# A new order for all steps of a four-layer vision tower with a selective scan

## The chip, the cores and the metric

The kernel runs on the 8 cores of one Trainium2 chip. Each core takes 8 of the 64 images and runs the same program; no core waits for another. The metric is the device time of the slowest core in microseconds (us). TensorE multiplies matrices; VectorE, ScalarE and GpSimd do the rest; SyncE issues most DMAs, ScalarE a few at the start. In the profile they are PE (its weight loads PEld), DVE, ACT, POOL and SP, and a name with q is the engine's queue.

## The reference

Every image is cut into 196 patches of 768 pixels, projected to 192 channels, and goes through four blocks, each added to its input:

```python
h = tok(x, W)                                # (64, 196, 192)
h = h + attn0(layernorm(h))                  # x + a decaying fast-weight memory, written by the first image
h = h + ffn0(layernorm(h))                   # 192 -> 768, gelu, -> 192
h = h + attn1(layernorm(h))                  # selective scan, below
h = h + ffn1(layernorm(h))                   # rms norm, 8-bit activations, ternary weights, silu gate, 192 -> 2 x 512 -> 192
# attn1: hidden, gate = split(x @ in_proj.T); hid = silu(conv4(hidden) + conv_b)
#        ts, Bm, Cm = split(hid @ x_proj.T); dt = softplus(ts @ dt_proj.T + b)
#        A = -exp(A_log)                     # (384, 16), the decay rates
#        state = exp(A * dt_t) * state + dt_t * Bm_t * hid_t      # 384 channels x 16 states, over 196 tokens
#        y_t = sum_n state * Cm_t;  out = ((y + hid * D) * silu(gate)) @ out_proj.T
```

## The kernel before

**Tiles.** The 8 images of a core are two groups g of 4. The tokens are seven tiles j of 28, taken in pairs p (the last pair has one tile). A step (name, g, p) works on 112 rows, one for each token of a tile in 4 images. For the scan, a group's tokens are cut in two chunks, so there are four chunks s; each has 3 blocks c of 128 channels and 16 states n: 48 units, 192 in all (i). One unit is exp on ScalarE into one of three PSUM banks (line 1067), the product dbu on VectorE (1328) or pdbu on GpSimd (1526), the scan on VectorE (1340), the product cmul on GpSimd (1537), and ssum on TensorE (819), which adds up over the states.

**Streams.** The work is a list of steps in streams: setup (the memory of the first image, then the matrices of the fast weights), quant (decay rates and ternary weights), front g p (tokens, first two blocks), mixer s (projections, convolution, dt), rows s (B and C broadcast to all partitions through DRAM), gate s, scan s c, back g p (out projection and the last block). The order of all 2151 steps is written out by hand: `AT` gives each step of each stream its place in one list, and `schedule()` sorts by it. Each engine's block walks the same list and emits the steps that are its own, with semaphore waits for what they read and for buffers that must come free. So an engine takes its steps strictly in the order of that list, and one that waits holds all behind it. `Plan` gives PSUM banks by the same order.

**The start.** SyncE issues the loads of the first image's patches, `wtok`, ident, `wk`, then xload 0 0, `wv`, `wg`, dec, `wq`, `wo`, xload 0 1, and the weights of the later stages. ScalarE issues mask, decp, waits for the patches, and then cw, cvec, b_dt and the three loads of the decay rates (rlog, rpick, rgath, line 900). x0tok (TensorE, 595) projects the first image; x0stats, x0aggr, x0eps (VectorE), x0rstd (GpSimd) and x0ln (VectorE, 1154 to 1167) normalize it; x0tr (TensorE, 602) and x0turn (ScalarE, 908) turn it; k0, v0 and gate (TensorE, 618) read that. The decay rates: ratepick (TensorE, 661) waits for rates_loaded; ratediag (VectorE, 1210); rategather (TensorE, 668); rate0 (ScalarE, 933), which the first exp needs. tok is line 678. cdiag (ScalarE, 1004) and qsum (ScalarE, 941) wait for the mixer's and the quantized block's weights. sigset (ScalarE, 905) is a sigmoid of one column that brings in the sigmoid's table; a table load is put in by the compiler wherever a function needs another table than the one before. qx is the conversion to bf16 on VectorE in the back streams (1410), peak5 line 1430.

The wait that the first steps meet, and the list that sets the order:

Of the kernel before, what the change touches and what calls it, by code (L numbers as in the profile page):

```python
# [185 lines left out]
def streams():  # L186
# [18 lines left out]
    back00=[812, 832, 1059, 846, 991, 1064, 1068, 1069, 1116, 1121, 1142, 1288, 1155, 1308, 1555, 1578, 1601, 1625, 1626, 1642, 1653, 1685, 1686, 1637, 1639, 1643, 1659, 1713, 1832, 1706, 1844, 1845, 2056, 1897, 1990, 2009, 2010, 2042, 2065, 2106],  # L205
    front01=[12, 56, 73, 80, 101, 102, 106, 107, 126, 127, 137, 138, 140, 142, 163, 164, 165, 168, 172, 173, 175, 176, 180, 184, 192, 190, 193, 191, 194, 208, 209, 214, 215, 216, 218, 219, 221, 224, 228],
    back01=[851, 858, 1124, 891, 998, 1143, 1146, 1147, 1164, 1195, 1203, 1292, 1224, 1346, 1577, 1600, 1602, 1715, 1716, 1730, 1773, 1781, 1977, 1782, 1787, 1794, 1826, 1860, 1985, 1837, 1991, 1992, 2057, 2001, 2002, 2030, 2043, 2044, 2099, 2139],
    front02=[132, 158, 160, 177, 179, 182, 183, 185, 206, 226, 243, 250, 251, 267, 268, 269, 275, 276, 282, 283, 302, 312, 313, 331, 338, 332, 339, 333, 340, 361, 366, 368, 369, 376, 378, 389, 391, 395, 428],
# [4 lines left out]
    back10=[1646, 1647, 1690, 1670, 1687, 1693, 1708, 1736, 1701, 1725, 1754, 1755, 1981, 1875, 1880, 1881, 1922, 1971, 1983, 1994, 2005, 2012, 2058, 1986, 1995, 1996, 2028, 2060, 2075, 2084, 2085, 2089, 2118, 2101, 2111, 2112, 2124, 2126, 2134, 2143],
    front11=[217, 301, 318, 329, 343, 344, 359, 385, 439, 497, 498, 600, 617, 635, 636, 652, 653, 662, 686, 697, 698, 702, 716, 717, 753, 743, 754, 756, 757, 781, 782, 814, 815, 826, 827, 859, 860, 870, 875],
    back11=[1648, 1660, 1902, 1671, 1688, 1906, 1907, 1928, 1918, 1921, 1929, 1961, 1982, 1962, 1974, 1978, 1984, 1987, 2006, 2007, 2052, 2061, 2082, 2029, 2031, 2050, 2066, 2070, 2083, 2086, 2088, 2091, 2127, 2104, 2113, 2114, 2125, 2130, 2142, 2148],
    front12=[396, 530, 543, 602, 845, 857, 882, 949, 967, 1075, 1077, 1081, 1090, 1095, 1120, 1123, 1152, 1159, 1160, 1170, 1175, 1179, 1187, 1200, 1207, 1202, 1208, 1212, 1214, 1235, 1236, 1245, 1246, 1249, 1253, 1290, 1314, 1383, 1384],
# [1426 lines left out]
```

## Time and profile before

| | us |
|---|---|
| median of 3 runs | 469.65 (469.56 to 469.97) |
| the profiled execution | 470.97 |
| its span on core 4, the slowest | 469.2 |
| spans of cores 0 to 3 | 466.1, 465.5, 466.5, 462.0 |
| spans of cores 5 to 7 | 466.3, 465.1, 463.1 |
| busy on core 4: PE, DVE, ACT, POOL | 402.2, 370.1, 333.7, 313.1 |
| scan 0 starts, scan 191 starts (core 4) | 135.4, 428.0 |

The span runs from the first to the last instruction of a core; some 1.8 us lie around it. Times in rows count from the start of the span, on core 4 unless a row says otherwise. A matmul of f32 shows as two instructions. "Idle before" is how long an engine stood still right before an instruction, and the arrow names what it waited for.

### The profile page before, as it was taken

What the parts mean: (1) busy time and instruction counts of PE and PEld (TensorE: products, weight loads), DVE (VectorE), ACT (ScalarE), POOL (GpSimd) and SP (SyncE); (2) the same over time, 40 slices, a digit from 0 to 9 for tenths busy, and PEclk for the clock granted to TensorE, in tenths of its full rate; (3) what the DMA queues carried; (4) which work ended last, traced back from release to release, by engine and by line L of the source; (5) the groups of instructions that cost most, each with busy time, mean ns of one, the idle gap of its engine ahead of it and who ended that gap; (6) DMA issues with size and microseconds to landing.
All of it is one profiled execution on the core that took longest, in us unless ns stands there. A gap on an engine that the chain in (4) does not pass through costs nothing. (4 is left out here: it accounts for less than half of the span.)

```text
span 469.2 us, 7869 instructions; the slowest of 8 cores (462.0 to 469.2 us)
## 1 busy us (share of the span) xinstructions
PE 402.2 (86%) x2379; PEld 332.2 (71%) x2379; DVE 370.1 (79%) x719; ACT 333.7 (71%) x779; POOL 313.1 (67%) x427
## 2 busy tenths in 40 slices
PE   7029999999999999999999989999975976567675
PEld 6019899996789888899866669877744844354545
DVE  0012463443767999999999999999999999999996
ACT  0102345324599879998988997899985888979775
POOL 0000001201157899999999997999997999989962
PEclk9758999999999999999999997999986797658956
DMA  7894010202199000288000696000049500000003
GB/s 220 226 216 109 1 32 0 60 0 60 55 267 294 30 1 0 90 190 196 3 1 2 203 243 188 2 0 1 1 115 222 138 2 0 1 1 1 2 15 88
DMA packets 18267, 38.44 MB, mean 82 GB/s; under 512 B 3649, under 2 KB 13537, under 8 KB 18130
## 3 DMA queue, kind: packets, MB, share of 16 engines
q1 hardware_dynamic: 16498, 37.73, 30.7%
q10 hardware_dynamic: 1728, 0.21, 0.4%
q8 instruction: 19, 0.31, 0.3%
q14 instruction: 22, 0.18, 0.1%
HBM read 36.53 MB, written 1.40 MB: 81 GB/s over the span
## 5 line engine op out<-in xcount | busy, mean ns | idle before, releaser
L1537 POOL TENSOR_TENSOR ssm_mem<-ssm_mem 128x448 f32<-128x448 f32 (+1 forms) x192 | 177.6, 953 | 10.4 <-DVE ssm_mem L1340 9.3
L1340 DVE TENSOR_TENSOR_SCAN ssm_mem<-bank,ssm_mem 128x452 f32<-128x452 f32 (+1 forms) x192 | 176.8, 962 | 5.5 <-ACT bank L1067 3.0
L819 PE MATMUL bank<-ident,ssm_mem 128*112 128x128 f32 (+1 forms) x672 | 106.9, 299 | 14.1 <-POOL ssm_mem L1537 11.0
L1067 ACT ACTIVATE bank<-ssm_mem,amat 128x448 f32<-128x448 f32 (+1 forms) x192 | 107.5, 579 | 7.8 <-DVE ssm_mem L1340 7.0
L819 PEld LDWEIGHTS bank<-ident,ssm_mem 128*112 128x112 f32 (+1 forms) x672 | 83.2, 147 | 36.5 <-POOL ssm_mem L1537 20.1
L1328 DVE TENSOR_TENSOR ssm_mem<-bank,ssm_mem 128x448 f32<-128x448 f32 (+1 forms) x144 | 75.1, 549 | 2.9 <-ACT ssm_mem L1039 1.8
L1526 POOL TENSOR_TENSOR ssm_mem<-ssm_mem 128x448 f32<-128x448 f32 (+1 forms) x48 | 48.9, 1021 | 6.1 <-PE bank L819 6.1
L728 PE MATMUL bank<-xT,wfi 96*128 96x224 f32 (+1 forms) x192 | 35.3, 336 | 0.2
L1067 ACT ACT_TABLE_LOAD x24 | 30.8, 1283 | 4.9 <-DVE bank L1317 4.5
L1483 POOL TENSOR_TENSOR small<-small,nhalf 112x2 f32<-112x2 f32 x6 | 4.2, 693 | 44.9 <-DVE small L1261 44.9
L728 PEld LDWEIGHTS bank<-xT,wfi 96*128 96x128 f32 x192 | 32.6, 192 | 0.9 <-DVE ssm_mem L1346 0.5
L678 PE MATMUL bank<-wtok,front_mem 128*112 128x192 f32 x168 | 31.4, 340 | 0.0
L1496 POOL TENSOR_TENSOR h<-h,xln 112x384 f32<-112x384 f32 (+1 forms) x8 | 7.2, 899 | 35.1 <-DVE xln L1294 35.1
L678 PEld LDWEIGHTS bank<-wtok,front_mem 128*112 128x112 f32 x168 | 28.4, 185 | 1.6 <-issue 1.3
L738 PE MATMUL bank<-wfo,front_mem 128*112 128x192 f32 x168 | 29.1, 328 | 0.2 <-ACT front_mem L984 0.2
L738 PEld LDWEIGHTS bank<-wfo,front_mem 128*112 128x112 f32 x168 | 27.2, 178 | 0.5 <-ACT front_mem L984 0.4
L1210 DVE TENSOR_TENSOR ssm_mem<-bank,ssm_mem 128x768 f32<-128x768 f32 x1 | 1.0, 957 | 30.1 <-PE bank L661 30.1
L1088 ACT ACTIVATE ssm_mem<-ssm_mem 128x4 f32<-128x4 f32 x96 | 17.5, 199 | 7.7 <-DVE ssm_mem L1340 7.4
L1471 POOL TENSOR_TENSOR ssm_mem<-ssm_mem,nhalf 98x2 f32<-98x2 f32 x1 | 0.7, 713 | 33.3 <-DVE ssm_mem L1163 33.3
L866 PE MATMUL bank<-qwi,front_mem 96*112 96x512 bf16 x56 | 19.7, 490 | 2.2 <-DVE small_b L1395 1.3
L961 ACT ACTIVATE xT<-bank 96x448 f32<-96x448 f32 (+1 forms) x24 | 11.5, 487 | 11.0 <-PE bank L580 10.9
L750 PE MATMUL bank<-xT,winp 96*128 96x448 f32 (+1 forms) x48 | 17.5, 497 | 1.6 <-ACT ssm_mem L1053 1.0
(177 smaller groups left out, 801.4 us busy)
## 6 DMA issues: line engine op xcount, KB each, us to landing
ssm_mem<-rows_scratch SPq DMA_DIRECT2D x15, 896.0 KB, 13.0
ssm_mem<-rows_scratch SPq DMA_DIRECT2D x16, 672.0 KB, 7.3
front_mem<-in_xt SPq DMA_DIRECT2D x6, 672.0 KB, 6.9
out_tiles<-h SPq DMA_DIRECT2D x6, 168.0 KB, 2.1
ssm_mem<-in_q_in SPq DMA_DIRECT2D x1, 768.0 KB, 16.2
front_mem<-in_xt SPq DMA_DIRECT2D x2, 336.0 KB, 9.8
ssm_mem<-in_x0t SPq DMA_DIRECT2D x2, 294.0 KB, 4.8
wtok<-in_w_tok SPq DMA_DIRECT2D x2, 288.0 KB, 5.9
```

What stands on the lines that cost most here:

```text
L678: mm = pe.matmul(ps(name, g, p)[0:TT, (j - a) * D:(j - a + 1) * D], xst[:, 2 * (p % 2) + j - a, k, :], wtok[:, k, :], start=k == 0, stop=k ...
L728: mm = pe.matmul(ps(name, g, p, k)[:, m * w:(m + 1) * w], wfi[0:kk, e, hc * 128:(hc + 1) * 128], xT[0:kk, e, a * TT:b * TT], start=e == 0, ...
L738: mm = pe.matmul(ps(name, g, p)[0:TT, (j - a) * D:(j - a + 1) * D], gT[:, hc, (j - a) * TT:(j - a + 1) * TT], wfo[:, hc, :], start=hc == 0 ...
L750: mm = pe.matmul(ps(name, s, c)[:, 0:width(s)], winp[:, e, I + c * 128:I + (c + 1) * 128], xT[0:DH, e, a * TT:b * TT], start=e == 0, stop= ...
L819: mm = pe.matmul(bank[0:rows, YBANK, q * 128:(q + 1) * 128], st[:, i % STBUF, at:at + rows], ident[:], start=n == q == 0, stop=n == N - 1 ...
L866: mm = pe.matmul(ps(name, g, j, half)[0:TT, :], qT[:, e, j * TT:(j + 1) * TT], qwi[:, e, half * FH:(half + 1) * FH], start=e == 0, stop=e ...
L1067: act.activation(carried(ps(name, i), s)[:, :, 1:], images(dt[:, c, :], s), ACT.Exp, scale=amat[:, c, n:n + 1]).then_inc(sems[name], 1)
L1088: act.activation(carry[:, i % UNITS, :], carried(st[:, i % STBUF, :], s)[:, :, LEN[0]], ACT.Copy).then_inc(sems[name], 1)
L1328: dve.tensor_tensor(carried(st[:, i % STBUF, :], s)[:, :, 1:], images(bank[:, UBANK, :], s), images(bc[:, 0, n, :], s), ALU.mult).then_inc ...
L1340: dve.tensor_tensor_scan(st[:, i % STBUF, 0:n], bank[:, i % RATES, 0:n], st[:, i % STBUF, 0:n], 0.0, ALU.mult, ALU.add).then_inc(sems[name ...
L1526: pool.tensor_tensor(carried(st[:, i % STBUF, :], s)[:, :, 1:], images(us, s), images(bc[:, 0, n, :], s), ALU.mult).then_inc(sems[name], 1)
L1537: pool.tensor_tensor(part, part, images(bc[:, 1, n, :], s), ALU.mult).then_inc(sems[name], 1)
```

## The change

Every number in `AT` is made anew; no step is added, taken away or altered, and no other line is touched. Of the streams that the start consists of (the others change in the same way):

```diff
--- before.py
+++ after.py
@@ -197,50 +197,50 @@
...
 AT = dict(
-    setup=[0, 2, 1, 134, 3, 7, 8, 9, 14, 15, 16, 18, 19, 30, 32, 21, 23, 26, 25, 27, 31, 44, 22, 24, 33, 20, 34, 40, 42, 36, 39, 41, 49, 43, 46, 45, 51, 48, 54, 47, 52, 55, 69, 50, 58, 65, 70, 53, 59, 66, 71, 61, 62, 67, 74, 72, 76, 68, 75, 77, 81, 85, 78, 82, 86, 104, 114, 79, 87, 91, 83, 88, 92, 115, 117, 84, 90, 95, 89, 93, 96, 116, 130, 94, 98, 103, 97, 99, 105, 124, 131, 108, 111, 121, 110, 112, 122, 129, 133, 113, 119, 123, 118, 120, 128, 135, 136, 197, 198, 232, 227, 262, 264],
-    quant=[4, 5, 6, 10, 150, 151, 152, 153, 169, 181, 189, 203, 204, 252, 253, 261],
-    spread=[280, 286, 290, 291, 292, 293, 314, 316],
-    cdiag=[154, 156, 157],
...
-    front00=[11, 13, 17, 28, 29, 35, 37, 38, 63, 64, 109, 125, 139, 141, 143, 144, 145, 146, 147, 148, 149, 159, 162, 166, 167, 170, 174, 178, 186, 187, 188, 195, 196, 199, 200, 201, 202, 205, 207],
...
-    mixer0=[231, 236, 241, 254, 229, 237, 242, 255, 230, 235, 245, 256, 258, 259, 260, 272, 273, 274, 279, 288, 289],
-    rows0=[265, 266, 296, 297, 341, 342, 349],
...
+    setup=[3, 2, 4, 11, 5, 7, 8, 9, 10, 12, 13, 14, 17, 18, 32, 19, 21, 23, 27, 28, 31, 33, 20, 22, 29, 26, 30, 34, 42, 35, 38, 39, 43, 55, 56, 40, 44, 59, 62, 41, 45, 60, 66, 46, 47, 61, 68, 48, 49, 63, 69, 50, 51, 64, 70, 52, 53, 65, 71, 74, 80, 81, 75, 82, 85, 111, 114, 77, 83, 86, 79, 84, 87, 112, 125, 88, 89, 90, 91, 92, 95, 123, 127, 93, 94, 100, 96, 99, 101, 128, 129, 102, 105, 107, 103, 106, 118, 130, 131, 104, 108, 119, 109, 110, 121, 134, 135, 216, 232, 235, 259, 260, 261],
+    quant=[148, 183, 184, 222, 115, 146, 147, 179, 182, 185, 186, 198, 199, 221, 226, 233],
+    spread=[281, 285, 282, 286, 283, 295, 287, 310],
+    cdiag=[73, 113, 160],
...
+    front00=[0, 6, 15, 16, 24, 25, 36, 37, 54, 58, 126, 133, 138, 140, 141, 144, 145, 149, 150, 151, 152, 153, 154, 165, 169, 166, 175, 172, 176, 177, 178, 193, 194, 195, 196, 197, 200, 201, 205],
...
+    mixer0=[225, 236, 237, 243, 223, 238, 239, 247, 224, 229, 248, 252, 257, 258, 306, 265, 270, 268, 272, 269, 276],
+    rows0=[318, 319, 323, 353, 396, 415, 452],
...
 )
```

Places of some steps in the list, before and after:

| step | engine | before | after |
|---|---|---|---|
| x0tok | TensorE | 3 | 5 |
| ratepick | TensorE | 4 | 148 |
| ratediag | VectorE | 5 | 183 |
| rategather | TensorE | 6 | 184 |
| rate0 | ScalarE | 10 | 222 |
| tok 0 0 0, tok 0 0 1 | TensorE | 13, 17 | 6, 15 |
| x0tr, x0turn | TensorE, ScalarE | 16, 18 | 13, 14 |
| sigset | ScalarE | 134 | 11 |
| first of k0, v0, gate | TensorE | 20 | 18 |
| amask 7 (a 7), cdiag 0 | ScalarE | 72 (a), 154 | 52 (a), 73 |
| qsum 0 | ScalarE | 150 | 115 |
| xload 1 2, save 0 | SyncE | 396, 260 | 245, 306 |
| tsm 0 | TensorE | 258 | 257 |
| brow0 0, exp 0 | ScalarE | 286, 304 | 285, 284 |
| scan 0, scan 191 | VectorE | 306, 1957 | 302, 1953 |
| qx 0 0, qx 1 0 | VectorE | 1555, 1880 | 1414, 1935 |

## Rows read from the trace of the kernel before

**Rows 1.** Page, part 2: busy tenths of the 40 slices of the span.

```profile
PE   7029999999999999999999989999975976567675
...
DVE  0012463443767999999999999999999999999996
```

**Rows 2.** Busy time by stretch: each engine (instructions), TensorE clock, DMA share, GB/s.

```profile
12.70:17.40 4.70, 0.04 (x1) 0.00 (x0) 0.00 (x0) 0.30 (x1) 0.00 (x0) 1.00 0.69 167
17.40:37.90 20.50, 5.09 (x43) 4.79 (x44) 3.37 (x9) 1.44 (x3) 0.71 (x1) 0.50 1.04 231
37.90:130.00 92.10, 92.09 (x584) 82.27 (x582) 43.01 (x128) 39.91 (x95) 10.65 (x20) 1.00 0.13 39
130.00:430.00 300.00, 267.95 (x1539) 214.92 (x1539) 288.70 (x495) 264.29 (x632) 276.33 (x344) 0.91 0.32 85
430.00:469.20 39.20, 27.22 (x178) 21.33 (x176) 34.07 (x85) 27.79 (x53) 25.03 (x56) 0.72 0.11 32
149.10:153.20 4.10, 4.10 (x31) 4.10 (x30) 3.40 (x8) 3.22 (x9) 3.18 (x5) 0.81 0.89 243
```

**Rows 3.** Timeline of the start: start, us, engine, line, operation, count, idle before.

```profile
3.08 0.47 SPq L514 DMA_DIRECT2D ssm_mem<-in_w_key  x1
...
4.06 0.74 SPq L514 DMA_DIRECT2D ssm_mem<-in_w_value  x1
...
13.53 5.05 SPq L514 DMA_DIRECT2D wdt<-in_w_dt  x1
...
17.10 1.28 ACT L933 ACT_TABLE_LOAD   x1 [17.10 <-issue]
...
31.66 0.28 PE L661 MATMUL bank<-ident,ssm_mem 16*128 16x16 f32 x1 [18.91 <-DMA ssm_mem<-in_gather_c]
...
32.96 0.62 DVE L1154 BATCH_NORM_STATS2 ssm_mem<-bank 98x6 f32<-98x192 f32 x2
...
33.09 1.85 PE L668 MATMUL bank<-ssm_mem 128*32 128x48 f32 x32 [1.15 <-DVE ssm_mem L1210]
...
34.87 3.69 PE L678 MATMUL bank<-wtok,front_mem 128*112 128x192 f32 x12
...
34.90 0.86 DVE L1167 TENSOR_SCALAR ssm_mem<-bank,ssm_mem 98x192 f32<-98x192 f32 x2 [0.83 <-POOL ssm_mem L1471]
...
38.74 2.13 PE L678 MATMUL bank<-wtok,front_mem 128*112 128x192 f32 x12
38.94 0.49 ACT L908 ACTIVATE ssm_mem<-bank 96x392 f32<-96x392 f32 x1 [3.47 <-PE bank L602]
...
40.70 8.13 PE L618 MATMUL bank<-ssm_mem 96*128 96x196 f32 x48
```

**Rows 4.** DMA issues: count, KB of one, median us from issue to landing.

```profile
ssm_mem<-in_w_key SPq DMA_DIRECT2D x1, 384.0 KB, 7.8
ssm_mem<-in_w_value SPq DMA_DIRECT2D x1, 384.0 KB, 9.8
...
wdt<-in_w_dt SPq DMA_DIRECT2D x1, 72.0 KB, 19.0
```

**Rows 5.** Page, part 5: the scans, busy and mean, idle before and its releaser.

```profile
L1340 DVE TENSOR_TENSOR_SCAN ssm_mem<-bank,ssm_mem 128x452 f32<-128x452 f32 (+1 forms) x192 | 176.8, 962 | 5.5 <-ACT bank L1067 3.0
```

**Rows 6.** Groups by line and shape: the wide conversions to bf16 (qx).

```profile
L1410 DVE TENSOR_SCALAR front_mem<-front_mem 112x384 bf16<-112x384 f32 x6 | 9.1, 1524 | 0.0
```

**Rows 7.** Timeline at the border of two chunks, around two conversions.

```profile
353.83 3.09 POOL L1537 TENSOR_TENSOR ssm_mem<-ssm_mem 128x448 f32<-128x448 f32 x3
...
355.00 4.07 DVE L1410 TENSOR_SCALAR front_mem<-front_mem 112x384 bf16<-112x384 f32 x1
...
360.32 0.34 DVE L1410 TENSOR_SCALAR front_mem<-front_mem 112x384 bf16<-112x384 f32 x1
```

**Rows 8.** Groups by line and shape: peak5.

```profile
L1430 DVE TENSOR_REDUCE small_b<-front_mem 112x1 f32<-112x512 f32 x14 | 9.2, 673 | 0.0
```

**Rows 9.** Line 618 on core 0: duration ns min/median/max, first and last start.

```profile
L618 PE MATMUL bank<-ssm_mem x48: 327/329/332, 38.3 to 46.1; 96*128 96x196 f32 x48
```

More of the change, by code:

```diff
@@ new lines @@
+    front01=[1, 67, 72, 78, 116, 117, 120, 122, 124, 132, 136, 137, 139, 143, 155, 156, 157, 158, 159, 163, 164, 170, 171, 173, 180, 174, 187, 181, 188, 191, 192, 206, 207, 208, 210, 211, 213, 214, 215],
+    back01=[851, 852, 1096, 899, 986, 1097, 1102, 1174, 1154, 1194, 1195, 1275, 1657, 1551, 1565, 1724, 1741, 1767, 1778, 1784, 1806, 1823, 1984, 1807, 1808, 1836, 1858, 1968, 1985, 1943, 1989, 2008, 2068, 2016, 2033, 2042, 2056, 2086, 2124, 2125],
+    front02=[57, 142, 161, 162, 167, 168, 189, 209, 212, 219, 230, 249, 255, 262, 263, 264, 266, 267, 275, 288, 294, 305, 307, 327, 336, 328, 337, 335, 345, 352, 359, 360, 369, 370, 379, 384, 399, 400, 411],
@@ new lines @@
+    back02=[1309, 1310, 1437, 1311, 1369, 1451, 1469, 1498, 1468, 1481, 1499, 1603, 1658, 1731, 1805, 1809, 1838, 1898, 1899, 1900, 1962, 1981, 2000, 1928, 1929, 1965, 1978, 2001, 2002, 2009, 2010, 2014, 2073, 2017, 2054, 2055, 2057, 2087, 2128, 2134],
+    front03=[76, 202, 204, 217, 218, 220, 231, 240, 241, 250, 251, 256, 277, 278, 280, 289, 290, 297, 303, 308, 344, 366, 367, 376, 385, 390, 387, 392, 397, 398, 406, 407, 424, 434, 435, 436, 441],
+    back03=[1312, 1519, 1351, 1430, 1543, 1594, 1617, 1607, 1616, 1665, 1781, 1863, 1794, 1819, 1883, 1889, 1946, 1963, 1987, 1988, 2019, 2065, 2025, 2071, 2074, 2103, 2075, 2099, 2100, 2107, 2117, 2133, 2135],
@@ new lines @@
+    front10=[190, 203, 234, 279, 301, 338, 361, 372, 408, 409, 423, 425, 438, 439, 454, 474, 511, 522, 533, 534, 553, 611, 612, 659, 662, 660, 668, 670, 673, 688, 689, 723, 776, 780, 781, 822, 835, 847, 861],
+    back10=[1618, 1642, 1709, 1652, 1672, 1714, 1803, 1816, 1779, 1804, 1820, 1842, 1971, 1869, 1935, 1936, 1937, 1979, 1991, 2003, 2005, 2062, 2066, 1980, 1996, 2004, 2006, 2063, 2072, 2082, 2085, 2089, 2104, 2095, 2106, 2113, 2118, 2121, 2137, 2147],
+    front11=[242, 292, 309, 316, 317, 354, 368, 386, 442, 478, 507, 584, 595, 631, 637, 655, 656, 657, 669, 701, 703, 705, 714, 715, 759, 760, 761, 762, 763, 795, 796, 799, 803, 824, 825, 850, 855, 856, 862],
@@ new lines @@
+    mixer1=[462, 471, 501, 531, 463, 472, 520, 535, 486, 489, 570, 579, 599, 600, 601, 614, 619, 633, 615, 620, 821, 802, 804, 881],
+    rows1=[624, 646, 671, 680, 716, 717, 718, 867],
+    gate1=[1023, 1046, 1044, 1048, 1047, 1049],
+    scan10=[702, 728, 727, 713, 731, 729, 732, 754, 767, 725, 722, 736, 730, 739, 755, 770, 726, 741, 737, 735, 747, 765, 771, 742, 738, 744, 753, 766, 782, 743, 746, 748, 756, 769, 805, 751, 757, 750, 758, 785, 808, 773, 764, 768, 784, 786, 809, 774, 787, 772, 789, 792, 812, 790, 788, 779, 791, 793, 814, 797, 794, 783, 798, 807, 815, 806, 801, 816, 829, 831, 845, 810, 823, 818, 832, 863, 866, 811, 828, 819, 833, 868, 873, 813, 830, 820, 838, 869, 876, 834, 837, 817, 839, 870, 880, 848, 857, 827, 859, 871, 894, 896, 999, 1000, 1135, 1268],
```

61 lines of the change are left out of this document (24 added, 37 removed).

## The prediction

> **What bounds the kernel now.** I read the page's slices first, then the busy time of the big stretches, then the start instruction by instruction. In the slices [rows 1] the reader sees four parts. TensorE stands nearly still in the second and third slice; then it is full from about 40 us on, while VectorE has little to do; from the fourteenth slice VectorE fills up and stays full to the last slice but a few; the end is a tail. In stretches [rows 2]: from 37.9 to 130 us TensorE is busy 92.09 of 92.10 us and bounds the kernel, VectorE 43.01; from 130 to 430 VectorE is busy 288.70 of 300, GpSimd 276.33, ScalarE 264.29, so VectorE bounds there; in the last 39.2 us VectorE has 34.07. So time is to be had in three places: the hole at the start (all of it, since TensorE is the bound right behind it), at most 11.3 us of VectorE's idle time in the scans, some 5 in the tail. Reordering alone takes no work away from a full engine.
>
> **The hole.** x0tok ends at 12.75; then TensorE waits 18.91 us, to 31.66, for the load of `rgath`, the last of three loads that the decay rates need [rows 3]. The wait is that of ratepick, which stands at 4, right behind x0tok at 3, in an engine that takes its steps in order; tok, x0tr, k0 and all else queue behind it. VectorE waits in ratediag (at 5), ahead of x0stats, for the same load, and ScalarE in rate0 (at 10). When it lands at 31.66, the rest of the start follows: ratepick, ratediag, rategather 33.09 to 34.94, first tok 3.69, x0tr, x0turn, second tok 2.13, and at 40.70 the first of the 48 matmuls of k0, v0 and gate (call this K). From K on TensorE has no gap.
>
> **The change part by part.** *Head.* ratepick goes to 148, ratediag and rategather to 183 and 184, rate0 to 222. K then hangs on three chains, read from [rows 3, 4]. (a) TensorE: x0tok ends 12.75; the first xload lies in the queue between w_key (issued 3.08, landed after 7.8, 10.9) and w_value (4.06, landed after 9.8, 13.9), so about 13 to 14; tok takes 2.13 at full clock, x0tr 0.5, the second tok 2.13: 18.4. (b) VectorE and GpSimd: from x0stats to the end of x0ln took 32.96 to 35.76, 2.8 us; from 12.75 this is 15.6, so x0tr is ready early. (c) ScalarE: its own DMA issues end at 17.10, then a table load of 1.28, sigset 0.2 (moved from 134 to 11, which takes over the load that gsig needed), x0turn 0.5: 19.1. The last chain is (c), so K starts at about 19.3 instead of 40.70: **-21.4**. What is late next is ScalarE's string of issues, not a load: the weights of k0 have landed at 10.9, of v0 and gate by about 17.
>
> *What comes back.* ratepick and rategather now stand in the stretch where TensorE is full: 0.28 + 1.85 = **+2.1** [rows 3]. Their loads are by then landed for long, and the wait of rategather on ratediag (1.15 us before) lies behind ten steps. Net -19.3 at the first scan's inputs, as all other TensorE work ahead of them is the same.
>
> *Waits brought forward.* cdiag 0 goes from 154 to 73 and waits on ScalarE for the mixer weights, of which w_dt lands last, at 13.5 + 19.0 = 32.5 [rows 4]. It stands behind amask 7: K at 19.3, 8.1 us for K, nine a and b steps at about 0.5, so ScalarE comes there at about 32. Queued behind it are embed and arow, which TensorE feeds only after all b steps and two tok, at about 39. Between 0 and 1.5 us of wait, hidden; nothing in the sum. qsum goes to 115, reached at about 48, its loads land by 40. xload 1 2 goes ahead of save 0 and the rows on SyncE; it waits for a tok that TensorE runs some 9 us ahead of tsm, so it doesn't hold save back; its transfer could push the first rows by 0 to 2 us, in which GpSimd waits for scans anyway: 0.
>
> *First scan.* Over all scans VectorE idled 5.5 us right before one, 3.0 of it for exp [rows 5]. exp 0 stood behind brow0 0 to 2, norm2 and a table load; now (304 to 284) it is ahead of brow0 and u. Between 0 and one table load, -1.3; I take half: **-0.7**.
>
> *Scans.* Counting the steps between scan 0 and scan 191 in both orders, with durations from the trace, VectorE has the same work (319.4 us of spans with overlap) in both; the milestones in between differ by at most 4.3 us and come back. ScalarE gets two more changes of table (55 for 53), 2.6 us at 1.28 each [rows 3], on an engine with 35 us idle there. 0 in the sum, between -5 and +5 for gaps opened and closed, from VectorE's 11.3 idle.
>
> *Conversions.* The wide conversions to bf16 (qx) take 9.1 us in six [rows 6], the longest 4.07 and the shortest 0.34 [rows 7]; the long one begins within a run of GpSimd multiplies that follow each other without a gap, and outlasts it; the short one has no GpSimd step beside it. Four of the six lie among the scans in both orders, 8.0 us in sum here. qx 0 0 moves from the border of two chunks (1555) to behind scan 127 (1414). GpSimd is 92% busy in the scans. All four at the shortest: -6.6; all at the longest: +8.3. I take 0, as the neighbours on GpSimd stay steps of the same kind.
>
> *Tail.* Behind scan 191 VectorE gets two more peak5 (0.67 each, [rows 8]) and two small steps and loses a ysum: about +1.0 of work, with 5 us idle there. **+0.5**.
>
> Sum: -21.4 + 2.1 - 0.7 + 0.5 = -19.5. The profiled execution was 470.97 us (span 469.2 and 1.8 around it), 1.3 above the median 469.65. So a like one gives 451.5, and the median **450.2**. The slowest core: core 4 has 469.2 - 40.7 = 428.5 behind K; core 0, whose K was at 38.3, 466.1 - 38.3 = 427.8 [rows 9]. Both get K near 19, so core 4's gain is not lost to another core by more than 0.7 us.
>
> **The rivals.**
> *Half clock.* The granted clock was 1.00 up to 17.4 us, 0.50 from 17.4 to 37.9 [rows 2], which is 6 us after work had come back. If the clock falls in the thinner stretch from 12.7 to 19.3 and stays so for as long, 18.6 us run at half; a tok takes 3.69 there against 2.13, so 18.6 holds 10.7 of full-clock work: +7.9, **458**. Against: TensorE has no hole over 1 us left. 9%.
> *Slower.* The same mechanism over the whole full stretch: each us of work at half costs 0.73 more, so from 27 us of work (47 us of time) on it eats the 19.5, and the kernel is slower; up to the end of the setup's matmuls and the first two hid groups, 32 us, it gives about **473**. Against: once at 1.00 it stayed there through the 92 us of rows 2. 2%.
> *Limited clock.* For 4 us about 149 core 4 had 0.81 [rows 2]. If that holds for the whole TensorE stretch of 96 us, it takes 0.73 x 0.23 = 17% more, 16 us: **466**. Against: the 92 us at 1.00 of the same rows, with all eight cores at the same work. 2%.
> The Trainium skill (TensorE: Matmul & The Clock Gate, "Seeing it yourself") says that once three cores of a die run dense matmuls, the clock is held at 13/16 while the load lasts; by that rule the sum would be the 466 of this rival, by the rows it is 450.2. The trace does not agree with it here: it shows 92 us of dense work at full clock, and the lower level for 4 us only.
> *Scans improve too.* Conversions fall into gaps and the waits for exp go: -6, **444**. For: the order is laid with other costs. Against: order takes no work from VectorE. 13%.
> *Scans get worse.* The three PSUM banks of exp leave VectorE idle more often, or conversions hit longer runs: +8, **458**; it would need 0.1 us more at every scan to become slower than before. 7%, of which 1% beyond that point.
> *The change does nothing*, as another early wait takes the hole's place (an unseen one in ScalarE's or VectorE's first steps): 469. 1%.
>
> **How the numbers follow.** The forecast, 450.2 with 446.5 to 454 around it, has 66%. Range: 444 to 457, which leaves out the far half of the clock rivals and a little below: about 2 in 10. Faster by over 0.2% (0.9 us, about what a measurement of this kernel can tell from no change): 0.96; within: 0.01; slower: 0.03.
>
> **What would show it.** Right: ratepick without idle time ahead of it; K near 19 on all cores; tsm of the first chunk near 102 (121.6 before), scan 0 near 115.4, scan 191 near 408.5, the same distance between them (293). Clock 1.00 between 12.7 and 38. Wrong: K above 21 (another early wait), a stretch of 0.50 after 17 us, wide conversions in sum far from 9.1 us, VectorE idle in the scans far from 11 us, a tail other than 39 us.

## The result, and the profile after

The changed kernel takes **450.80 us** (median of four runs, 448.92 to 451.69), the kernel before beside it 469.81: ratio **0.9586**, 95% interval 0.9550 to 0.9623. A second set of four runs gave 449.17 and 0.9553 (0.9520 to 0.9587). The profiled execution is 448.92, its slowest core (core 2) spans 447.1, and the eight cores span 442.6 to 447.1.

The page's slices of the changed kernel, against [rows 1]:

```profile
PE   7899999999999999999999999988887777667575
...
DVE  0245553562899999999999979998998998998996
...
PEclk9999999999999999999999979999966968678768
```

The hole in the second and third slice is gone, and TensorE is full from the third slice on. VectorE fills up in the eleventh slice, not in the fourteenth. Busy time by stretch on core 2, with the columns of [rows 2]: the new start, the stretch from the first projection matmul to the first scan, the scans, the tail.

```profile
12.50:19.00 6.50, 4.54 (x29) 4.16 (x28) 2.60 (x8) 1.86 (x4) 0.72 (x1) 1.00 0.84 212
19.00:111.00 92.00, 91.94 (x609) 81.81 (x609) 44.81 (x127) 41.80 (x100) 12.86 (x21) 1.00 0.38 94
111.00:405.70 294.70, 265.58 (x1528) 213.51 (x1528) 280.01 (x494) 262.20 (x625) 275.10 (x344) 0.91 0.31 83
405.70:447.10 41.40, 26.29 (x177) 19.33 (x175) 36.41 (x89) 31.19 (x56) 26.34 (x56) 0.79 0.10 30
```

TensorE is the bound up to the first scan as before, now for 92 us from 19 on, and all of it at full clock. The timeline of the start on core 2, against [rows 3]:

```profile
12.57 0.63 DVE L1154 BATCH_NORM_STATS2 ssm_mem<-bank 98x6 f32<-98x192 f32 x2 [10.61 <-PE bank L595]
...
13.64 2.21 PE L678 MATMUL bank<-wtok,front_mem 128*112 128x192 f32 x12 [1.11 <-DMA front_mem<-in_xt]
...
15.68 0.50 PE L602 MATMUL bank<-ident,ssm_mem 98*96 98x98 f32 x4
...
16.02 2.13 PE L678 MATMUL bank<-wtok,front_mem 128*112 128x192 f32 x12
16.64 0.46 ACTq L900 DMA_DIRECT2D ssm_mem<-in_gather_c  x1
17.13 1.28 ACT L905 ACT_TABLE_LOAD   x1 [17.13 <-issue]
...
18.53 0.47 ACT L908 ACTIVATE ssm_mem<-bank 96x392 f32<-96x392 f32 x1
...
19.06 1.26 PE L618 MATMUL bank<-ssm_mem 96*128 96x196 f32 x6 [0.91 <-ACT ssm_mem L908]
```

K is 19.06 here, and it hangs on ScalarE: its last DMA issue, the table load, x0turn. TensorE waits 0.91 us for it. K on the other cores (duration of one matmul, first and last start; core 1, the earliest, and core 5, the latest):

```profile
L618 PE MATMUL bank<-ssm_mem x48: 327/329/332, 17.9 to 25.7; 96*128 96x196 f32 x48
...
L618 PE MATMUL bank<-ssm_mem x48: 328/329/332, 19.8 to 27.6; 96*128 96x196 f32 x48
```

The page's group of the scans, for [rows 5]:

```profile
L1340 DVE TENSOR_TENSOR_SCAN ssm_mem<-bank,ssm_mem 128x452 f32<-128x452 f32 (+1 forms) x192 | 178.1, 970 | 5.8 <-ACT bank L1067 3.6
```

The wide conversions on core 2, for [rows 6]:

```profile
L1410 DVE TENSOR_SCALAR front_mem<-front_mem 112x384 bf16<-112x384 f32 x6 | 3.7, 614 | 0.0
```

The scans' durations and their first and last start on core 2:

```profile
L1340 DVE TENSOR_TENSOR_SCAN ssm_mem<-bank,ssm_mem x192: 832/968/1107, 113.4 to 404.3; 128x452 f32<-128x452 f32 x96, 128x340 f32<-128x340 f32 x96
```

Most of the reading below goes by one table. For every kernel it takes from each core's timeline the start of the first instruction of L618 (K), of scans 0, 96, 144 and 191 (the first, 97th, 145th and last of L1340) and the end, and gives the mean over the eight cores in us. In the kernels with an added table of positions the same code stands 3 to 58 lines further down: the scans are L1343 in e11 and L1398 in e6.

| kernel | K | to scan 0 | to 96 | to 144 | to 191 | to the end | sum | median run | ratio, 95% |
|---|---|---|---|---|---|---|---|---|---|
| before | 39.8 | 94.7 | 142.5 | 80.3 | 66.9 | 41.3 | 465.5 | 469.81 | |
| after | 18.6 | 94.2 | 141.5 | 80.4 | 67.5 | 42.8 | 445.0 | 450.80 | 0.9550 to 0.9623 |
| after_again | 18.6 | 94.4 | 141.5 | 80.1 | 67.6 | 42.8 | 445.1 | 449.17 | 0.9520 to 0.9587 |
| e1_rates_late | 19.3 | 97.1 | 142.2 | 79.7 | 66.8 | 41.3 | 446.4 | 450.55 | 0.9540 to 0.9651 |
| e2_rates_first | 40.6 | 93.7 | 141.5 | 80.8 | 67.4 | 42.8 | 466.7 | 473.06 | 1.0015 to 1.0088 |
| e3_new_head_old_rest | 18.8 | 94.4 | 143.0 | 79.1 | 66.1 | 40.9 | 442.2 | 448.23 | 0.9484 to 0.9601 |
| e5_new_to_last_scan | 19.1 | 94.2 | 141.5 | 80.3 | 67.6 | 47.6 | 450.4 | 455.72 | 0.9631 to 0.9761 |
| e6_conversion_later | 18.6 | 94.2 | 143.0 | 79.4 | 69.0 | 41.0 | 445.3 | 450.17 | 0.9546 to 0.9615 |
| e7_early_loads_old_order | 19.6 | 94.7 | 142.2 | 79.4 | 66.2 | 41.1 | 443.3 | 448.13 | 0.9486 to 0.9590 |
| e8_early_loads_new_order | 21.8 | 96.2 | 141.9 | 80.0 | 67.1 | 42.8 | 449.7 | 453.98 | 0.9635 to 0.9692 |
| e9_new_to_scan96 | 18.9 | 94.2 | 141.5 | 80.4 | 66.2 | 40.6 | 441.9 | 447.40 | 0.9474 to 0.9549 |
| e10_new_to_scan144 | 19.4 | 94.4 | 141.5 | 80.4 | 67.4 | 40.8 | 443.9 | 449.81 | 0.9504 to 0.9588 |
| e11_rates_in_the_gap | 21.6 | 96.1 | 141.9 | 80.6 | 67.5 | 42.8 | 450.4 | 454.45 | 0.9623 to 0.9685 |
| e12_rate0_too | 21.1 | 93.7 | 141.8 | 79.3 | 66.8 | 42.8 | 445.5 | 451.74 | 0.9529 to 0.9598 |

The gain of the mean core is 465.5 - 445.0 = 20.5 us, and K alone gives 21.2 of it. The stretch from K to scan 0 is alike on all cores of a kernel to 0.1 us where the clock stays at full speed, so 0.3 us is a difference there. From scan 96 on the cores of one kernel differ by up to 5 us in one column, with stretches of half clock near 256 us on some of them and with the conversions, so a mean of these columns is good to about half a microsecond.

### The profile page after: what moved, and what is told of

It is laid out like the page before. It is cut to its first block and busy times, and to the rows that moved or that the text cites. A ratio compares the mean times of both kernels' runs of the same rounds, so it can differ in the third digit from the quotient of the medians.

```text
span 447.1 us, 7874 instructions; the slowest of 8 cores (442.6 to 447.1 us)
## 1 busy us (share of the span) xinstructions
PE 397.9 (89%) x2379; PEld 327.5 (73%) x2379; DVE 364.8 (82%) x719; ACT 337.1 (75%) x781; POOL 315.4 (71%) x427
## 5 line engine op out<-in xcount | busy, mean ns | idle before, releaser
L1340 DVE TENSOR_TENSOR_SCAN ssm_mem<-bank,ssm_mem 128x452 f32<-128x452 f32 (+1 forms) x192 | 178.1, 970 | 5.8 <-ACT bank L1067 3.6
L819 PE MATMUL bank<-ident,ssm_mem 128*112 128x128 f32 (+1 forms) x672 | 106.3, 300 | 19.6 <-POOL ssm_mem L1537 18.4
L1328 DVE TENSOR_TENSOR ssm_mem<-bank,ssm_mem 128x448 f32<-128x448 f32 (+1 forms) x144 | 76.0, 556 | 4.8 <-PE bank L819 3.2
L1526 POOL TENSOR_TENSOR ssm_mem<-ssm_mem 128x448 f32<-128x448 f32 (+1 forms) x48 | 48.7, 1016 | 9.1 <-PE bank L819 6.3
L1483 POOL TENSOR_TENSOR small<-small,nhalf 112x2 f32<-112x2 f32 x6 | 5.8, 967 | 49.9 <-DVE small L1261 49.9
L678 PE MATMUL bank<-wtok,front_mem 128*112 128x192 f32 x168 | 29.5, 327 | 1.1 <-DMA front_mem<-in_xt 1.1
L678 PEld LDWEIGHTS bank<-wtok,front_mem 128*112 128x112 f32 x168 | 27.0, 177 | 2.5 <-DMA front_mem<-in_xt 1.4
L961 ACT ACTIVATE xT<-bank 96x448 f32<-96x448 f32 (+1 forms) x24 | 11.6, 483 | 18.7 <-PE bank L580 18.6
L767 PE MATMUL bank<-xT,winp 96*128 96x448 f32 (+1 forms) x48 | 17.7, 497 | 0.0
L750 PE MATMUL bank<-xT,winp 96*128 96x448 f32 (+1 forms) x48 | 17.4, 495 | 0.0
L841 PE MATMUL bank<-wop,ssm_mem 128*112 128x192 f32 x84 | 16.3, 345 | 1.2 <-ACT front_mem L1112 0.8
```

Source lines behind the costliest of these rows:

```text
L678: mm = pe.matmul(ps(name, g, p)[0:TT, (j - a) * D:(j - a + 1) * D], xst[:, 2 * (p % 2) + j - a, k, :], wtok[:, k, :], start=k == 0, stop=k ...
L767: mm = pe.matmul(to, winp[:, e, c * 128:(c + 1) * 128], tile_columns(e, a, b), start=e == 0, stop=e == 1)
L819: mm = pe.matmul(bank[0:rows, YBANK, q * 128:(q + 1) * 128], st[:, i % STBUF, at:at + rows], ident[:], start=n == q == 0, stop=n == N - 1 ...
L1328: dve.tensor_tensor(carried(st[:, i % STBUF, :], s)[:, :, 1:], images(bank[:, UBANK, :], s), images(bc[:, 0, n, :], s), ALU.mult).then_inc ...
L1340: dve.tensor_tensor_scan(st[:, i % STBUF, 0:n], bank[:, i % RATES, 0:n], st[:, i % STBUF, 0:n], 0.0, ALU.mult, ALU.add).then_inc(sems[name ...
L1526: pool.tensor_tensor(carried(st[:, i % STBUF, :], s)[:, :, 1:], images(us, s), images(bc[:, 0, n, :], s), ALU.mult).then_inc(sems[name], 1)
```

## The experiments

**The rate steps alone.** The kernel before, with only its four rate steps moved to the places that the changed kernel gives them; and the changed kernel with only these four moved back to the head. A small table overrides the positions:

```diff
+MOVED = {('ratepick',): 152.1, ('ratediag',): 169.1, ('rategather',): 191.1, ('rate0',): 225.1}   # on before
+MOVED = {('ratepick',): 5.1, ('ratediag',): 5.2, ('rategather',): 5.3, ('rate0',): 5.4}           # on after
-    placed = [(at, n, step) for ...
+    placed = [(MOVED.get(step, at), n, step) for ...
```

> The kernel before, with only the four steps of the decay rates moved: ratepick behind qtot (152), ratediag behind qfloor, rategather behind the third hid of pair 1, rate0 ahead of the first tap. All else in the old order. If the wait of ratepick is the whole cause: K (the first matmul of k0, v0 and gate) falls from 38 to 42 us to about 19, the stretch from K to scan 0 grows by about 2 us for the two TensorE steps (94.7 to 96.7), the scans and the tail stay, so 469.8 - 21 + 2 = 450.8, the same as the new order within 1.5 us. If the new order as a whole carries the gain, K falls less or the stretch behind it loses it again: 455 to 465.

> The new order, with the four steps of the decay rates put back right behind x0tok. If the wait is the whole cause: K back at 38 to 42 us, the stretch behind it 2 us shorter (94.2 to 92), so 450.8 + 21.2 - 2.1 = 470, the same as before within 1.5 us. If the rest of the new order gains by itself, it stays clearly under 469: 455 to 465.

Measured: 450.55 and 473.06 us. Four steps of some two thousand make the whole gain (ratio 0.9596 against 0.9586), and the new order without them is 0.1 to 0.9% slower than the kernel before. So the gain is the hole's, and the rest of the new order brings nothing of it.

The pair also prices the steps in their late places: 97.1 - 94.7 = 2.4 us from K to scan 0 in the old order, 94.2 - 93.7 = 0.5 in the new one. The timeline of the first of the two kernels on core 0 shows the 2.4: the gather takes 1.1 us of TensorE, and a table load for rate0 makes TensorE wait as well.

```profile
77.56 1.13 PE L671 MATMUL bank<-ssm_mem 128*32 128x48 f32 x32
...
87.27 1.28 ACT L936 ACT_TABLE_LOAD   x1
...
89.10 0.30 PE L642 MATMUL bank<-ident,front_mem 96*112 96x96 f32 x1 [0.98 <-ACT amat L938]
```

Step by step against the kernel before, ratepick adds 0.25, rategather 1.0 and rate0 1.2. On core 4 of the changed kernel the same gather (L668 at 75.94) and the same table load stand in other company:

```profile
75.94 1.13 PE L668 MATMUL bank<-ssm_mem 128*32 128x48 f32 x32
...
86.69 1.28 ACT L933 ACT_TABLE_LOAD   x1
```

No TensorE wait follows the table load, and the gather moves the next ffn matmuls by 0.3 only.

**Where the rest of the order is better or worse.** Both tables of positions in one kernel, the new one up to a scan and the old one behind it:

```diff
+    head, rest = ordered(AT_NEW), ordered(AT)
+    head = head[:head.index(('scan', 0)) + 1]      # ('scan', 191) in the second
+    return head + [step for step in rest if step not in head]
```

> The new order up to scan 0, then the old order of all steps that are left. From the cores' means of the two traces: K to scan 0 as in the new order, scan 0 at 112.8; scans 289.7 (old) in place of 289.4 (new); behind scan 191 41.3 (old) in place of 42.8 (new). If the phases add up: 450.8 + 0.3 - 1.5 = 449.6. If the old rest relied on what the old head had finished early, 452 or more.

> The new order up to scan 191, then the old order of the steps that are left. The stretch behind scan 191 took 42.8 us on average of the cores in the new order, 41.3 in the old. If the sequence of the tail's steps costs the 1.5 us: 449.3. If it is the work that the new order leaves for the tail (two more peak5, two small steps), it stays: 450.8, within 0.5.

Measured: 448.23 and 455.72 us. The new head with the old rest is no slower than the changed kernel, 2.8 us less for the mean core: 1.3 less from scan 96 to 144, 1.4 less from there to 191, 1.9 less in the tail, and 1.5 more from scan 0 to 96. The second missed both expectations. Its tail is 47.6 us, 4.8 longer than with the new tail behind the same scans. VectorE's waits in it on core 6 (total, times, longest):

```profile
DVE front_mem L1475 <- ACT front_mem L1167: 4.7, 3, 3.6
DVE ssm_mem L1395 <- ACT bank L1122: 1.2, 1, 1.2
```

VectorE idles 10.7 us behind scan 191 there, 5.0 in the changed kernel. The old tail is fit to what the old scans leave over. Behind the new scans it lets VectorE wait for sgl (L1167), which the new tail does not. A tail can't be judged apart from the order ahead of it.

**One conversion later.** On e3's kernel, qx 1 0 with its transposes and copy back moved from behind scan 182 to behind dbu 188:

```diff
+MOVED = {('qx', 1, 0): 1926.1, ('qt', 1, 0): 1926.2, ('qturn', 1, 0): 1926.3}
```

> The order of the third run (the changed kernel's steps up to the first scan, the kernel before's behind it), with one conversion of the tail, qx 1 0 with its transposes and its copy back, moved from behind scan 182 to behind dbu 188, the place that the changed kernel gives it. In the kernel before, with the old place, this conversion takes 2.6 us on every core beside back to back GpSimd steps; in the changed kernel 0.35 to 1.3. If VectorE is what ends last there, as the two cores of the third run on which it happened to be short say (64.3 us from scan 144 to scan 191 there, 66.7 on the others), the stretch loses 1.7 us on all cores and the time is about 446.5. The rival: what the conversion no longer holds up is held up elsewhere, or the waiting moves with it, and the time stays near 448.2 (or above, if the later copy back lets TensorE wait).

Measured: 450.17 us, 1.9 above e3, and 3.1 more for the mean core. The conversion did become short, 0.36 us (2.63 in e3's kernel on the same core), and scan 182 started 2.5 us earlier, counted from scan 144. But scans 144 to 191 took 69.0 instead of 66.1. The waits on core 0 between 392 and 401 us say why (in this kernel the transposes are L916, the conversion L1468, qturn L1159, ssum L877):

```profile
ACT front_mem L1159 <- PE bank L916: 4.5, 1, 4.5
PE bank L916 <- DVE front_mem L1468: 4.4, 1, 4.4
POOL ssm_mem L1584 <- PE bank L877: 4.1, 1, 4.1
DVE ssm_mem L1386 <- PE bank L877: 3.1, 1, 3.1
```

TensorE was ahead. It stood 4.4 us in the transposes (L916) until VectorE came to the conversion (L1468), ScalarE's qturn stood behind it, and GpSimd and VectorE waited for the matmuls queued behind the transposes. The rival held, in its second form: the place that makes the conversion cheap is dear for the engine that reads it.

**The hole without any reordering.** The kernel before, the three rate loads issued ahead of the masks on ScalarE's queue:

```diff
+            for dst, src in ((rlog, a_log), (rpick, pick_c[R:R + N, 0]), (rgath, gather_c)):
+                act.dma_start(dst, src).then_inc(rates_loaded, 16)
             for dst, src in ((mask[:], mask_c), (decp[:], decp_c)):
 ...
-            for dst, src in ((rlog, a_log), (rpick, pick_c[R:R + N, 0]), (rgath, gather_c)):
-                act.dma_start(dst, src).then_inc(rates_loaded, 16)
```

> The kernel before with one edit: the three loads of the decay rates are the first that ScalarE issues, ahead of the masks, where they were the last; no step of the order is moved. If the hole of 20 us at the head is the landing of these loads and nothing in the position of the steps, it goes: the first matmul of the projections starts near 20 us instead of 40, the stretch to the first scan stays at 94.7 and the time is about 449.5 to 450.5. The rival: the rate steps, a matmul and the GpSimd gather among them, hold TensorE and VectorE up where they stand, or the masks and the input's loads land later for it; then the first matmul starts well behind 20 us, and the time lies between 452 and 470 by so much.

Measured: **448.13 us**, ratio 0.9538. It moves no step and is at least as fast as the changed kernel beside it on the same chip (449.17). TensorE's timeline of it on core 2:

```profile
11.95 0.23 PE L661 MATMUL bank<-ident,ssm_mem 16*128 16x16 f32 x1
13.34 1.13 PE L668 MATMUL bank<-ssm_mem 128*32 128x48 f32 x32 [1.16 <-DVE ssm_mem L1210]
14.59 2.21 PE L678 MATMUL bank<-wtok,front_mem 128*112 128x192 f32 x12
16.63 0.50 PE L602 MATMUL bank<-ident,ssm_mem 98*96 98x98 f32 x4
```

The pick has no wait, and the gather (on TensorE, not on GpSimd as my expectation has it) lies in the time in which TensorE would wait for the first tokens' load anyway (1.11 us in the changed kernel). So neither the place of the steps nor that of the loads is the fault alone: steps moved behind the loads (e1) and loads moved ahead of the steps (e7) both take the hole away, and the second needs no new order.

**The same in the new order.** The changed kernel with the early loads; first with ratepick at 5.1, ratediag at 12.1, rategather at 15.1; then with ratediag at 9.7, rategather at 9.8 and tok 0 0 0 behind it at 9.9; then with rate0 at 10.5 too:

```diff
+MOVED = {('ratepick',): 5.1, ('ratediag',): 12.1, ('rategather',): 15.1}
+MOVED = {('ratepick',): 5.1, ('ratediag',): 9.7, ('rategather',): 9.8, ('tok', 0, 0, 0): 9.9}
+MOVED = {('ratepick',): 5.1, ('ratediag',): 9.7, ('rategather',): 9.8, ('tok', 0, 0, 0): 9.9, ('rate0',): 10.5}
```

> The changed kernel with the loads of the rates issued first and three of the four rate steps back at the head (the pick at position 5, the diagonal at 12, the gather at 15); the fourth, rate0, stays. If these steps cost about 0.5 us where the changed kernel has them, as the second run says (94.2 us against 93.7 from the first projection matmul to the first scan), and nothing at the head, the time is 450.4, not to be told from 450.8. By my forecast's price for them, 2.1, it would be 448.7. If the three loads ahead of the others delay what ScalarE issues for the first transposes, the head grows by what the issues take, about 0.2 us each, and the time is 451.4.

> The changed kernel once more, beside the three others on the same chip: 450.8 us, with 448.9 to 451.7 by its four runs so far. It is the mark for the comparison with the first and the third of this group.

> The run with the early loads in the new order came out 4 us slow: its gather of the rates stood behind the second matmul group of the projections' input, where nothing hides its 1.1 us, and TensorE stood idle for 3 us before the input's landing and then ran at half clock on six of eight cores. Here the pick and the gather stand ahead of the first matmul group on the transposed input, in that idle time, as in the run with the old order, and the diagonal behind x0eps on VectorE. If that is the cause, the first matmul of the projections starts at 18.5 to 19.6 us, five or more cores are without half clock there, and the stretch to the first scan is 93.7 to 94.2: 449 to 450.5. The rival: the loads ahead of the others, or the new order with the rates out of its middle, cost the 2 us in the stretch to the first scan by themselves (96.2 on every core there); then it stays at 96.2 and the time is near 452.

> The run before, with one step more at the head: rate0, ScalarE's reading of the gathered rates, at position 10.5 where it stood at 222. There, as in the other run with early loads in the changed order, it left the gather's result in bank 3 of TensorE's results from 15 us to 90 us, so that the groups a, b and m went round four banks instead of five; that is my new account of the 96.1 us from the first projection matmul to the first scan on every core of both runs, where the changed kernel takes 94.2. If it holds, the stretch is back at 93.7 to 94.2, the first matmul of the projections starts near 19.5, and the time is 449 to 451. The rival: the early loads or the order without rates in its middle cost it, whatever the banks; then the stretch stays at 96.1 and the time at 454.5. A third cost could come at the head: two table loads of ScalarE stand ahead of x0turn again (exp and sigmoid, 1.28 us each), which puts the first matmul later by as much as 1.3 us where ScalarE is what ends last.

Measured: 453.98, 454.45 and 451.74 us, the changed kernel 449.17. The first two missed in time, and K to scan 0 came to 96.2 and 96.1 us on every core, 2 above the changed kernel's, where removing steps from this stretch should have shortened it. Placing the gather in the idle time (e11) changed nothing in it, so that guess of mine fell. (Half clock at the head of e8 is on five cores, not on six as my expectation for e11 has it.) What both kernels share is that rate0, which reads the gather's result, stayed at 222. The plan gives that result one of the five banks of TensorE's results that the setup goes round, and it is held until it is read: in e11 the groups a, b and m get banks 0, 1, 2 and 4 only, in e12 all five. The groups a and b of TensorE (64 matmuls) on core 4 in the changed kernel, then a, b and m in e11 and in e12:

```profile
L629 PE MATMUL bank<-ssm_mem 64*96 64x196 f32 x64 | 7.1, 335 | 0.0
```

```profile
L632 PE MATMUL bank<-ssm_mem 64*96 64x196 f32 x64 | 8.4, 338 | 0.1
L652 PE MATMUL bank<-front_mem,ssm_mem 112*96 112x192 f32 x48 | 8.4, 329 | 0.6 <-DVE front_mem L1204 0.6
```

```profile
L632 PE MATMUL bank<-ssm_mem 64*96 64x196 f32 x64 | 7.1, 335 | 0.0
L652 PE MATMUL bank<-front_mem,ssm_mem 112*96 112x192 f32 x48 | 8.1, 326 | 0.0
```

With rate0 at the head the stretch is 93.7 on all eight cores: 2.4 us for one bank held. The theory of the held bank, written before the run, gave 93.7 to 94.2. The run moves rate0's own work too, but that is no rival for the 2 us: the changed kernel has rate0 at 222 as well and takes 94.2. And the time lies where the banks are short, 1.3 us in a and b and 0.9 in m. The 93.7 is also that of e2, so the rate steps cost 0.5 in the changed kernel, twice measured. What e12 gains there it gives back at K, 21.1 in the mean where 19.5 was expected, so that its time missed the expected 449 to 451 (K was 19.5 to 20.6 on the cores that kept full clock, core 4's a 19.8, with TensorE waiting 1.95 us for ratediag ahead of the gather). In the three places tried, the new order's head is no better with the rate steps in it.

**The best joint.** The new order up to scan 96, or up to scan 144, and the old one behind (the diff of e3 with `('scan', 96)` and `('scan', 144)`):

> The changed kernel's order up to scan 96, the kernel before's behind it. By the means over the cores so far, the changed order is the better one up to there (18.6 + 94.2 + 141.5 = 254.3 us to scan 96; the third run, with the old order behind the first scan, 18.8 + 94.4 + 143.0 = 256.2), and the old one is the better behind it (79.1 + 66.1 + 40.9 = 186.1; the changed kernel 80.4 + 67.5 + 42.8 = 190.7). If the stretches add up, the mean core ends at 440.4, 1.8 before the third run's, and the time is about 446.5. The rival: the joint costs, as it did at the last scan in the run that changed over there (4.8 us), since the old order finds other steps put off than it was made for; then the time is 448 to 452, and the stretch from scan 96 to 144 is longer than 80.3.

> The same with the change over at scan 144. If the stretches add up: 254.3 + 80.4 + 66.1 + 40.9 = 441.7 for the mean core, about 447.7 for the time, and the stretch from scan 144 to 191 about 66 instead of 67.5. The rival, that the joint costs because the steps put off differ, gives more than 68 there or more than 42 behind the last scan, and 449 to 453. Together with the run that changes over at scan 96 it tells whether the changed order's surplus of 4.6 us behind scan 96 belongs to its tail or to what its earlier part leaves for the tail to do.

Measured: **447.40** and 449.81 us. The first has the lowest median of the study (ratio 0.9512, 0.9474 to 0.9549), some half a per cent below the changed kernel by its two sets; the interval of the second set overlaps with it, and so do those of e3 and e7, from which it can't be told apart. It gained where the table said (141.5 up to scan 96, 40.6 in the tail), and lost 1.3 against e3 between scans 96 and 144, so that the mean core ends at 441.9 instead of the 440.4 expected; VectorE idles 3.4 us there, 1.5 in e3. So the time lies between the forecast and the rival (a joint that costs); why it costs was not followed up. With the joint at 144, scans 144 to 191 take 67.4, between the two expectations, and the tail is 40.8, so the 42.8 of the changed kernel is its own tail's and not a debt of its scans. e5 showed that this holds only as long as the old order gets its last scans to prepare that tail.

## Why the prediction was right, and where it was not

*Time and sign*: 450.2 predicted, 450.80 and 449.17 measured, within 444 to 457. The medians moved by 19.0 us, the mean core of the two profiled executions by 20.5: the sum of -19.5 stands between them. Milestones of core 2: the copy behind the first tsm 102.2 (102 predicted), scan 0 at 113.4 (115.4), scan 191 at 404.3 (408.5).

*K*: predicted 40.70 to 19.3, -21.4. Measured 39.8 to 18.6 in the mean, **-21.2**. Chain (c) as worked out ended last on core 2, to 0.1 us (x0turn 18.53 to 19.00). On the seven other cores x0turn was done before TensorE came to K (on cores 3, 6 and 7 ScalarE's issues ended by 15 us), and TensorE's own chain (a) set K, at 17.9 to 18.6 where the clock was full (on core 7 with 0.3 us in it of a wait for chain (b), for x0ln). So "what is late next is ScalarE's string of issues" held for one core of eight. e7 confirms that the landing made all of the hole, e1 that the four steps are all of the gain.

*The rate steps come back*: predicted +2.1; measured **+0.5** in the changed kernel. This is the term that failed, in size and in make-up. I took rategather at its 1.85 us of [rows 3], which were taken at half clock; in the full stretch it is 1.13. I charged the whole of it, where 0.3 came through. And I left out rate0, whose table load costs 1.2 us in e1 and nothing in the changed kernel. The +2.1 was near the 2.4 of e1 by two errors that cancel, and it is the price of another order. A step's price belongs to its neighbours.

*First scan*: predicted -0.7. Without the rate steps the stretch is 93.7 against 94.7, **-1.0**. Right in sign, and the two terms together: +1.4 predicted, -0.5 measured.

*Waits brought forward*: cdiag 0 stood at 32.91 with 0.59 us of wait for w_dt, inside the 0 to 1.5 given, and TensorE had no gap: 0, as predicted.

*Scans*: predicted 0. From scan 0 to 191 the mean went from 289.7 to 289.4. That looks right, but it is two changes that cancel. In the mean of the cores VectorE's busy time in this stretch fell from 282.0 to 278.6 us and its idle time rose from 7.7 to 10.9. The prediction names this as a sign of being wrong: 11.3 us of idle time in [rows 2], 14.7 in the row of core 2 above. By stretches, the idle time fell from 4.9 to 3.2 up to scan 96, rose from 2.0 to 3.1 up to scan 144 (0.8 on core 0, which kept full clock near 256 us) and from 0.9 to 4.6 behind that, there on every core. Core 4 in both kernels, from scan 144 to scan 191:

```profile
361.20:428.00 66.80, 46.76 (x225) 33.42 (x226) 65.99 (x123) 57.58 (x140) 60.25 (x80) 0.76 0.13 33
```

```profile
333.50:401.50 68.00, 49.98 (x230) 35.81 (x230) 63.01 (x121) 57.94 (x137) 63.67 (x89) 0.73 0.16 43
```

Part of the last rise stands right behind table loads of ScalarE, whose 2.6 us I had put at nothing because ScalarE idles elsewhere. Scan 190 of the changed kernel on core 4 waits for an exp that waits for its table:

```profile
398.86 1.28 ACT L1067 ACT_TABLE_LOAD   x1
...
400.16 1.01 ACT L1067 ACTIVATE bank<-ssm_mem,amat 128x336 f32<-128x336 f32 x2
400.73 1.62 DVE L1340 TENSOR_TENSOR_SCAN ssm_mem<-bank,ssm_mem 128x340 f32<-128x340 f32 x2 [1.22 <-ACT bank L1067]
```

Waits for exp between scans 144 and 191 come to 2.4 us there, 0.7 before. They are fewer earlier: over all scans exp makes VectorE wait 3.6 us on core 2, 3.0 before. The other new waits stand ahead of steps that are no scans. That the time which the shorter conversions gave (next point) turned into waiting is what e6 showed for one of them; for the changed kernel it is argued only. As terms of the sum, the zeros for scans and conversions are right by offset, not by their reasons.

*Conversions*: predicted 0 within -6.6 to +8.3. On core 2 the six wide ones take 3.7 us ([rows 6]: 9.1), but over all cores the mean of all eight went from 7.7 to 6.9 only. The profiled core 4 of before was one of two cores whose first one took 4 us; the other six had shorter ones. Among the scans they fell by 2.4 us in the mean (6.3 to 3.9), in the tail they grew by 1.6 (1.4 to 3.0). So 0 was right for neither stretch, and the core on which I read the rows was not the common one. That the wait comes from GpSimd's neighbourhood fits e6 (2.63 to 0.36 us when moved) and the pair of cores in the last section; no run took GpSimd's steps away. The Trainium skill (GPSIMD Engine Reference, section "1. Specifications") states that GpSimd shares its memory interfaces with VectorE, with contention for VectorE's instructions in a two-port mode or with two inputs from memory. The trace agrees as far as the same conversion takes 2.63 us beside a run of GpSimd steps in e3 and 0.36 in e6, where it meets the last 0.1 us of a single one; in which mode it ran no run shows.

*Tail*: predicted +0.5, measured **+1.5**. VectorE's busy time behind the last scan, core 4 before and core 2 after:

```profile
428.00:469.20 41.20, 29.22 (x186) 22.68 (x184) 36.07 (x89) 29.78 (x56) 27.03 (x59) 0.71 0.10 30
```

```profile
404.30:447.10 42.80, 27.69 (x184) 20.58 (x182) 37.81 (x91) 32.49 (x60) 27.56 (x57) 0.78 0.10 29
```

Busy +1.7, idle 5.1 and 5.0. I had the two peak5 (7.9 to 9.0 us), and missed the conversions: the three in the tail (L1410) take 3.0 us after and 1.4 before. The 5 us of idle time that I let take part of the work took next to none of it: it is 5.4 us before and 5.0 after in the mean of the cores.

*Slowest core*: predicted core 4 by [rows 9]. It was core 2, whose stretch from scan 96 to 144 is 81.9, core 4's 79.7. The clock on it:

```profile
255.90:262.70 6.80, 6.18 (x25) 5.58 (x26) 4.76 (x12) 5.22 (x13) 5.24 (x10) 0.50 1.10 264
```

Cores 2 and 6, with 6.8 us at half clock there, took 81.9 and 82.3 from scan 96 to 144; the four with 3.4 us 79.6 to 80.6; cores 0 and 5, with none, 78.6 and 79.5. Core 2 is behind core 0, the fastest, by 3.3 us there, of 4.5 in all.

*The clock rivals.* The half clock came on core 5 alone, from 15.1 to 18.5 us, and put its K at 19.8 (in after_again on core 2 alone, from 22.3 to 25.7). It did not stay, so the 458 did not come. The limited clock did not come either: 92 us of dense matmuls from 19 us on ran at 1.00, and no core of the changed kernel showed 0.81. The Trainium skill (TensorE: Matmul & The Clock Gate, "Seeing it yourself") has that level held while the load lasts once three cores of a die run dense matmuls; the trace does not agree with it here. Where 0.81 showed, in e12 on cores 2 and 3, two stretches of under 4 us each cost them 1.0 us from scan 0 to 96:

```profile
120.40:124.30 3.90, 3.90 (x25) 3.76 (x24) 2.52 (x5) 3.12 (x6) 2.23 (x4) 0.81 1.05 241
```

So the head was right as worked out, and the rest of the sum came near by terms that partly offset each other: 1.9 us better than forecast from K to scan 0, 1.0 worse in the tail, and among the scans 3.2 us more idle time against 3.5 less work on VectorE.

## What to carry to other kernels

Where an in-order engine waits for a load, look first at the place of the load in its queue: here three DMA issues moved ahead, with no step moved, were worth the same 21 us as a new order of two thousand steps. A step moved out of the way costs what its new neighbours don't hide, its table load and the readers of its result included; and a result left unread holds its buffer, which cost more (2.4 us) than the step. Take the price of a step at the clock that it will run at, and an order's tail together with the steps ahead of it.

## What the runs showed of the hardware that I had not expected

One and the same conversion, qx 1 0 of the kernel e7, takes 2.63 us on core 0 and 0.55 on core 1. GpSimd's and VectorE's timeline, core 0, then core 1:

```profile
386.65 0.90 POOL L1526 TENSOR_TENSOR ssm_mem<-ssm_mem 128x336 f32<-128x336 f32 x1
...
387.51 2.42 POOL L1537 TENSOR_TENSOR ssm_mem<-ssm_mem 128x336 f32<-128x336 f32 x3
387.52 2.63 DVE L1410 TENSOR_SCALAR front_mem<-front_mem 112x384 bf16<-112x384 f32 x1
```

```profile
386.34 0.90 POOL L1526 TENSOR_TENSOR ssm_mem<-ssm_mem 128x336 f32<-128x336 f32 x1 [0.23 <-PE bank L819]
386.90 0.55 DVE L1410 TENSOR_SCALAR front_mem<-front_mem 112x384 bf16<-112x384 f32 x1
387.20 4.14 POOL L1537 TENSOR_TENSOR ssm_mem<-ssm_mem 128x336 f32<-128x336 f32 x5
```

On core 0 GpSimd's steps follow each other without a gap, the conversion starts 0.01 us behind the start of a run of three and ends 0.2 behind its end. On core 1 it comes 0.3 us before the next run begins, and gets through. GpSimd has no gap there either: the conversion starts beside L1526 and ends 0.2 us behind the end of that. So what counts is which GpSimd step or run it meets (in e6 too it ends 0.2 us behind the end of the one that it meets). A few tenths of a microsecond between the engines decide over 2 us: scans 144 to 191 take 64.3 us on cores 1 and 2, where it was short, and 66.4 to 68.1 on the six others. Whether room on GpSimd beside the conversion would make it short on every core was not tried.

Half clock can come while TensorE looks busy: on core 2 of the changed kernel TensorE was busy for 12.60 of the 13.90 us before it fell at 255.9 (6.10 of the last 6.80), and for 6.18 of 6.80 at half clock. At the start it goes with waits only in part. In e8 five cores waited 2.5 to 3.9 us for the first tokens' load and had it (K 21.8 to 23.5), three waited 1.5 to 2.2 and did not. In e11 all eight waited about 2 us for ratediag, and five had it (K up to 25.1). In the changed kernel cores 0, 5 and 6 waited 2.5, 2.4 and 2.0 us for the tokens, and only core 5 had it. What it cost there: from the first token matmul to K core 5 took 6.0 us, core 4 4.35. What brings it on one core and not on another is not shown.
